# A gated cross-attention and expert kernel: the vector work of GpSimd (POOL) in another order

## The chip, the cores and the metric

The kernel runs on one core of one Trainium2 chip. The metric is the device time of one execution in microseconds (us), as the median of several runs. The engines are named as in the profile: PE is TensorE, DVE is VectorE, ACT is ScalarE, POOL is GpSimd, SP is SyncE (which here only issues transfers). Each engine works through its own list of instructions in order and stops at a semaphore that has not reached its count.

## The reference

```python
x = x + tanh(g_xattn[0]) * xattn(layernorm(x), ctx_768, Wq, Wk, Wv, Wo, bo)   # 8 batches x 512 tokens x 256, 4 heads
x = x + tanh(g_ffn[0]) * ffn(layernorm(x), router_..., expert_..., w1, b1, w2, b2)

def ffn(x, ...):                        # 4096 tokens, 8 experts, 1024 hidden, top 2
    logits = ln(x) @ router_w.T + router_b
    topw, topi = top_k(softmax(logits), 2)
    gates = ... topw / sum(topw) at topi
    ys = for each expert: gelu(ln_e(x) @ W1.T + B1) @ W2.T + B2
    return sum over experts of gates * ys
```

The kernel sends each token only to its two experts: it writes the normalised rows of a token into a table in HBM, sorted by expert, and later reads them back in tiles of 256 rows.

## The kernel before

**Stages.** Up to about 340 us of the span the kernel works through 8 batches of attention, 39 us each; the rest is 36 tiles of expert work. Nothing of the expert part is touched.

**A batch of attention** has 16 units (4 heads x 4 blocks of 128 queries), about 2.4 us each. In each unit PE transposes the probabilities (L1145), computes the scores of two units ahead, and weighs the values of the unit before (`weigh`, L1059). Between these stand `side` steps, named by the table `UNIT_OF`, which gives each its unit. Some of them belong to the next batch of attention: `xT0`, `xT1` (units 2 and 3, the transposed normalised x), `k0` to `v1`, with `q0` at unit 7. Others finish the batch before: `oT`, `out0`, `out1` (units 2.5 and 3.5), `zT0`, `zT1` (units 9.5 and 10, the transposed normalised z), `logits` at unit 12 (the router's product) and `prefix` at unit 14 (the counts that give each row its place in the table). In this text "batch b" is the loop's b: in it, batch b's attention runs while batch b - 1 is finished and batch b + 1 is prepared.

**Precision by two parts.** Products take their operands as a high part in float16 and a low part, the rest. For xT and zT, ACT writes the high part (L847) and a float32 copy (L851), and POOL computes the low part from them (`turned_low`, L741). `NEEDS = {"q0": "xT1", "logits": "zT1", "out0": "oT1"}` makes PE wait ahead of `q0` for the low part of xT1 and ahead of `logits` for that of zT1; as PE is in order, all behind them waits too.

**POOL's other work in a batch:** `ctx_low` (L695, low part of the next context, after ACT's L838 of unit 0), `residual` (L700, adds the output bias to x2; DVE's `out0` at L1472 waits for it), `w1_scale` twice (L722) and `w1_low` twice (L717) for two pieces of the experts' first weights, `scale_of_z` (L709 to L712, after DVE's statistics of units 3 and 4, L1366 and L1371), `scale_of_x` (L688 to L691, after DVE's statistics of units 6 to 9, L1354 and L1359), and `scatter` (L733): 8 indirect DMAs that send the rows of batch b - 2 to the table, 4 for each of a token's two experts. POOL spends about a microsecond on the issue of each.

POOL's order is the order in which its `batch` is written. `scale_of_x(b + 2)` runs in batches 0 to 5, `scatter(b - 2)` in batches 2 to 7. The lines that set the waits in question are these:

```python
def scale_of_x(b):                       # L683
    pool.wait_ge(ln_stats, b + 1)        # from DVE L1359
def scatter(b, choices=(0, 1)):          # rows_ready comes from DVE's places, L1457, after prefix
    pool.wait_ge(rows_ready, b + 1)
def side(step, b, par):                  # PE
    if step.needs:
        pe.wait_ge(turned_lo if from_turned else side_done, count)
```

Of the kernel before, what the change touches and what calls it, by code (L numbers as in the profile page):

```python
# [38 lines left out]
def build(nc, x, ctxT, g_xattn, g_ffn, WqT, WkT, WvT, WoT, bo, rls, rlb, rwT, rb, els, elb, w1T, b1, w2T, b2, out):  # L39
    B, S, D = x.shape  # L40
# [33 lines left out]
    with ExitStack() as stack:  # L74
# [4 lines left out]
        def sem(name):  # L79
            return stack.enter_context(nc.semaphore(name))  # L80
# [168 lines left out]
        rows_ready, rows_sent, gates_written = sem("rows_ready"), sem("rows_sent"), sem("gates_written")  # L249
# [53 lines left out]
        def numbered(names, n0, turned0, own0, hi0, kinds=TURNED, banks=2):  # L303


            steps, turned, own, hi, at = [], turned0, own0, hi0, {}
            for i, name in enumerate(names):
                is_turned = name.rstrip("01") in kinds
                before = steps[i - banks] if i >= banks else None
                bank_before = (side_done, own0 - 1 + i)  # L310
                if before:
                    bank_before = (side_done, before.k + 1) if not before.turned else (turned_lo, before.k + 1) if n0 == 0 else (turned_copied, before.k - 1)
                elif n0 == 0:
                    bank_before = (side_done, 0)
                at[name] = (is_turned, (turned if is_turned else own) + 1)
                steps.append(Step(name, is_turned, i % banks, n0 + i, turned if is_turned else own, hi, bank_before, at.get(NEEDS.get(name))))
                turned += is_turned
                own += not is_turned
                hi += not is_turned and name.rstrip("01") not in ("out", "logits", "prefix")
            return steps  # L320
# [6 lines left out]
        def steps_of(b):  # L327


            if isinstance(b, int) and b == 0:  # L330
                return numbered(PRE, 8, 2, 6, 6)
            names = POST if isinstance(b, int) and b == B - 1 else BOTH
            return numbered(names, b * 16, b * 4, b * 12, b * 8 + 4)
# [10 lines left out]
        def settle(eng):  # L344


            eng.sem_inc(settled, 1)
# [69 lines left out]
        def w1_pieces(b):  # L417

            return range(4) if b == 0 else range(2 * b + 2, min(2 * b + 4, PIECES))
# [27 lines left out]
        def rows_sent_by(b):  # L447

            return b * (2 * NT_TOK * 16) + 16
# [205 lines left out]
        def _(pool):  # L655
# [27 lines left out]
            def scale_of_x(b):  # L683

                pool.wait_ge(ln_stats, b + 1)
                settle(pool)
                wait(pool, ln_done, b)
                pool.tensor_tensor(rs[:, 10, :], mv[:, 0, :, 0], minus[:, :], ALU.mult)  # L688
                link(ln_step, b * X_STEPS + 1, pool.tensor_scalar(rs[:, 0, :], mv[:, 0, :, 1], LN_EPS, None, ALU.add))
                link(ln_step, b * X_STEPS + 2, pool.tensor_tensor(rs[:, 1, :], rs[:, 0, :], half[:, :], ALU.pow))  # L690
                pool.tensor_tensor(rs[:, 11, :], rs[:, 10, :], rs[:, 1, :], ALU.mult).then_inc(x_scale_ready, 1)  # L691

            def ctx_low(b):
                pool.wait_ge(ctx_hi_done, b + 1)
                pool.tensor_tensor(ctx_lo[0:KVP], ctx_in[0:KVP], ctx_hi[0:KVP], ALU.subtract).then_inc(ctx_lo_done, 1)  # L695

            def residual(b):

                pool.wait_ge(xres_loaded, 16 * (b + 1))
                pool.tensor_tensor(x2, x2, tanh_bo[:, :].unsqueeze(1).to_broadcast([P, NT_TOK, D]), ALU.add).then_inc(res_ready, 1)  # L700

            def scale_of_z(b):


                pool.wait_ge(z_stats, b + 1)
                settle(pool)
                c = b * Z_STEPS
                var = mv[:, 1, :, 1]
                pool.tensor_tensor(rs[:, 8, :], mv[:, 1, :, 0], minus[:, :], ALU.mult)  # L709
                link(z_step, c + 1, pool.tensor_scalar(rs[:, 2, :], var, 1.0 + LN2_EPS, LN_EPS * LN2_EPS, ALU.mult, ALU.add))  # L710
                link(z_step, c + 2, pool.tensor_tensor(rs[:, 7, :], rs[:, 2, :], half[:, :], ALU.pow))
                pool.tensor_tensor(rs[:, 9, :], rs[:, 8, :], rs[:, 7, :], ALU.mult).then_inc(z_scale_ready, 1)  # L712

            def w1_low(n, s):
                cols = slice(n * H, (n + 1) * H) if isinstance(n, int) else bass.ds(n * H, H)
                pool.wait_ge(stage_hi, n + 1)
                pool.tensor_tensor(w1_lo[:, cols], stage[s][:, :], w1_hi[:, cols], ALU.subtract).then_inc(stage_lo, 1)  # L717

            def w1_scale(n, s):

                pool.wait_ge(stage_in[s], (n // 2 + 1) * 16)
                pool.tensor_scalar(stage[s][:, :], stage[s][:, :], W_SCALE, None, ALU.mult).then_inc(stage_scaled, 1)  # L722

            def scatter(b, choices=(0, 1)):

                if 0 in choices:
                    pool.wait_ge(rows_ready, b + 1)
                    pool.wait_ge(gates_written, b + 1)
                    pool.wait_ge(rows_sent, rows_sent_by(b))
                    settle(pool)  # L730
                for k in choices:
                    for j in range(NT_TOK):
                        pool.indirect_dma_start(rows_dram[:, :], bass.IndirectOffsetOnAxis(ap=slot_i[b % 2][:, k, j:j + 1], axis=0),  # L733
                                                rows_w[b % 2][:, j, :], None).then_inc(rows_sent, 16)

            def turned_low(step):

                dst_hi, dst_lo = {"xT": (xT_hi, xT_lo), "zT": (zrT_hi, zrT_lo)}[step.kind]
                pool.wait_ge(turned_hi, step.k + 1)
                pool.wait_ge(turned_copied, step.k - 1)  # L740
                pool.tensor_tensor(dst_lo[:, step.half, :], turned[step.half], dst_hi[:, step.half, :], ALU.subtract).then_inc(turned_lo, 1)  # L741
# [5 lines left out]
            scale_of_x(1)  # L747

            def batch(b, par):
                final = b == B - 1  # L750
                if not final:
                    ctx_low(b + 1)
                    if b == 0:
                        pool.wait_ge(gates_done, 1)
                        residual(0)
                    if b > 1:
                        residual(b - 1)
                else:
                    residual(b - 1)
                    scatter(b - 2, (0,))  # L760
                for n in w1_pieces(b)[:2]:
                    w1_scale(n, n % 2)
                if b > 0:
                    scale_of_z(b - 1)
                for step in steps_of(b):
                    if step.kind == "xT":
                        turned_low(step)
                if final:
                    scatter(b - 2, (1,))
                for n in w1_pieces(b)[:2]:  # L770
                    w1_low(n, n % 2)
                if b == B - 2:
                    pool.wait_ge(pv_mm, b * UNITS)
                    pool.memset(v_last[:, :, :, HD:HDS], 1.0).then_inc(values_one, 1)
                for n in w1_pieces(b)[2:]:
                    w1_scale(n, n % 2)
                for step in steps_of(b):
                    if step.kind == "zT":
                        turned_low(step)
                if b + X_AHEAD < B:  # L780
                    scale_of_x(b + X_AHEAD)
                for n in w1_pieces(b)[2:]:
                    w1_low(n, n % 2)
                if b > 1 and not final:
                    scatter(b - 2)

            over_batches(pool, batch)
            residual(B - 1)
            scatter(B - 2)
# [1084 lines left out]
```

## Time and profile before

| | |
|---|---|
| median of 3 runs | 759.29 us (759.21 to 760.83) |
| the profiled execution's own time | 760.34 us |
| its span, first to last instruction | 758.6 us |
| busy: PE, DVE, ACT, POOL | 705.3, 590.3, 451.9, 359.1 us |
| mean granted clock of TensorE | 0.992 of full |
| one batch of attention (batches 2 to 5) | 39.05 us |

The span is some 1.7 us shorter than the execution's time. The share of busy time of an engine is a mean over both parts of the kernel; for the attention part it is the stretches of one batch each that tell. In the timeline, rows merge neighbouring instructions of one line, and the idle time of the engine ahead of a row stands in brackets with what ended it.

### The profile page before, as it was taken

The page shows a single profiled execution, that of the slowest core. Times are in us where ns is not written, and L with a number is a line of the kernel's source. Part 1 is how long each engine was busy: PE and PEld are TensorE (multiplying, and loading weights), DVE is VectorE, ACT ScalarE, POOL GpSimd, SP SyncE. Part 2 cuts the span into 40 slices and gives each one's busy share as a digit, 9 for nine tenths or more (in the row PEclk, how much of TensorE's full clock was granted, in tenths as well). Part 3 has the DMA queues.
Part 4 walks back from the last instruction along what each step waited for, and adds up shares of the span by engine and source line. Part 5 has one row for each costly group of instructions (what it writes and reads, how often), then busy time and mean ns, then how long its engine had stood idle before and what let it go on. Part 6 is the DMA issues. An engine that isn't in the chain of part 4 may idle for free.

```text
span 758.6 us, 22693 instructions
## 1 busy us (share of the span) xinstructions
PE 705.3 (93%) x7282; PEld 593.1 (78%) x7283; DVE 590.3 (78%) x1423; ACT 451.9 (60%) x913; POOL 359.1 (47%) x297
## 2 busy tenths in 40 slices
PE   8778989898989899979999999999899999999994
PEld 6646676766666667878889989888889888889884
DVE  5788898989898988987678787777677767777763
ACT  3769888888888888877655533433434323333421
POOL 3487546777778686545226413322223053322333
PEclk9999999999999999989999999999999999999998
DMA  8754443636372727775235523345333843323313
GB/s 216 218 117 129 130 117 97 205 89 212 86 216 65 210 71 210 216 237 162 44 50 171 97 41 58 49 105 154 100 44 52 257 60 52 50 48 42 56 18 39
DMA packets 69300, 86.98 MB, mean 115 GB/s; under 512 B 7776, under 2 KB 62304, under 8 KB 69024
## 3 DMA queue, kind: packets, MB, share of 16 engines
q1 hardware_dynamic: 55696, 67.63, 31.8%
q0 software_dynamic: 13520, 18.23, 14.5%
q8 instruction: 52, 0.85, 0.5%
q14 instruction: 32, 0.26, 0.1%
HBM read 44.25 MB, written 29.00 MB: 97 GB/s over the span
## 4 chain that ended last, share of the span: by engine, by line
PE 51%; DVE 16%; ACT 9%; issue 9%; POOL 7%; DMA 5%; DVEq 1%; SPq 0%; ACTq 0%; POOLq 0%
PE psum L1059 46%; DVE neg_max L1661 3%; DVE arena L1531 2%; POOL arena L741 2%; ACT arena L910 2%; DMA rows_r<-expert_rows 2%; ACT arena L928 2%; PE psum L1082 2%; PE psum L1195 1%; PE psum L1145 1%; POOL expert_rows L733 1%; DMA acc_rows<-v_y,y_idx 1%; DVE arena L1565 1%; DMA out<-v_y,y_idx 1%; DVEq L387 1%
## 5 line engine op out<-in xcount | busy, mean ns | idle before, releaser
L986 ACT ACTIVATE late<-psum,b_s 128x256 f32<-128x256 f32 (+1 forms) x320 | 125.1, 451 | 140.3 <-PE psum L1059 140.2
L1059 PE MATMUL psum<-arena,late 128*128 x1728 | 194.6, 273 | 0.7 <-issue 0.4
L1059 PE MATMUL psum<-v_z,w_hi 128*128 128x256 f16 (+1 forms) x1248 | 186.3, 262 | 4.3 <-DVE v_z L1695 4.0
L1059 PEld LDWEIGHTS psum<-arena,late 128*128 128x128 f16 x1728 | 168.8, 98 | 20.6 <-issue 1.4
L1059 PE MATMUL psum<-v_z,w_lo 128*128 128x256 f16 x496 | 135.2, 273 | 0.0
L804 POOL DMA_INDIRECT acc_rows<-v_y,y_idx x40 | 65.1, 1627 | 148.1 <-DVE v_y L1742 124.1
L1059 PEld LDWEIGHTS psum<-v_z,w_hi 128*128 x1248 | 116.1, 98 | 17.7 <-issue 6.2
L1716 DVE TENSOR_TENSOR late<-late 128x512 f16<-128x512 f32 x144 | 98.8, 693 | 8.3 <-ACT late L999 4.5
L804 POOL DMA_INDIRECT out<-v_y,y_idx x30 | 47.5, 1585 | 111.4 <-DVE v_y L1742 67.3
L910 ACT ACTIVATE arena<-psum,neg_max 128x512 f32<-128x512 f32 x128 | 88.5, 692 | 12.4 <-DVE neg_max L1661 12.4
L1661 DVE TENSOR_REDUCE neg_max<-psum 128x1 f32<-128x512 f32 x128 | 87.0, 681 | 3.9 <-PE psum L1059 2.9
L1531 DVE TENSOR_TENSOR arena<-psum,arena 128x512 f16<-128x512 f32 x112 | 76.6, 684 | 15.1 <-ACT arena L928 14.7
L1145 PE MATMUL psum<-ident,arena 128*128 128x128 f32 x512 | 80.7, 280 | 6.3 <-ACT arena L910 6.1
L928 ACT ACTIVATE arena<-psum 128x512 f16<-128x512 f32 (+1 forms) x128 | 77.3, 604 | 6.0 <-PE psum L1145 5.8
L1059 PE MATMUL psum<-arena 128*128 128x512 f16 x256 | 76.0, 379 | 0.8 <-DMA arena<-arena 0.8
L914 ACT ACTIVATE v_z<-v_z 128x512 f16<-128x512 f32 x35 | 22.0, 629 | 83.3 <-DVE v_z L1686 83.3
L1714 DVE CAST late<-late 128x512 f16<-128x512 f32 x108 | 46.4, 430 | 24.6 <-ACT late L986 20.3
L1145 PEld LDWEIGHTS psum<-ident,arena 128*128 128x128 f32 x512 | 55.2, 141 | 9.8 <-ACT arena L910 6.9
L1059 PEld LDWEIGHTS psum<-v_z,w_lo 128*128 x496 | 48.5, 98 | 5.7
L1686 DVE TENSOR_SCALAR v_z<-psum,els_s,elb_s 128x256 f32<-128x256 f32 (+1 forms) x80 | 37.3, 512 | 18.7 <-issue 17.1
L1059 PEld LDWEIGHTS psum<-v_y,arena 128*128 128x128 f16 (+1 forms) x704 | 40.8, 118 | 12.7 <-DVE arena L1531 6.6
L722 POOL TENSOR_SCALAR stage<-stage 128x1024 f32<-128x1024 f32 x16 | 44.7, 2802 | 4.2 <-DMA stage<-in_w1T 3.6
(242 smaller groups left out, 1179.8 us busy)
## 6 DMA issues: line engine op xcount, KB each, us to landing
arena<-arena SPq DMA_DIRECT2D x92, 128.0 KB, 2.4
rows_r<-expert_rows SPq DMA_DIRECT2D x32, 260.0 KB
stage<-in_w1T SPq DMA_DIRECT2D x16, 512.0 KB, 6.1
arena<-in_x SPq DMA_DIRECT2D x8, 512.0 KB, 4.2
late<-in_x SPq DMA_DIRECT2D x8, 512.0 KB, 4.9
late<-in_w2T SPq DMA_DIRECT2D x8, 512.0 KB, 5.5
acc_rows<-late SPq DMA_DIRECT2D x8, 512.0 KB, 3.2
stage<-in_w2T SPq DMA_DIRECT2D x8, 512.0 KB, 6.3
```

The lines of the kernel that those rows point to most:

```text
L722: pool.tensor_scalar(stage[s][:, :], stage[s][:, :], W_SCALE, None, ALU.mult).then_inc(stage_scaled, 1)
L804: pool.indirect_dma_start(to, bass.IndirectOffsetOnAxis(ap=y_idx[par][:, s:s + 1], axis=0), y_out[par][:, s, :], None, compute_op=ALU.add) ...
L910: act.activation(prob[t], bank_s[t], ACT.Exp, bias=neg_max[:, t:t + 1]).then_inc(exp_done, 1)
L928: act.activation(pT[t] if final else pT_hi[t], bank_t[t], ACT.Copy).then_inc(pT_hi_done, 1)
L986: last = act.activation(hid[:, m, cols], bank_h[m][:, cols], ACT.Gelu, bias=b1_s[:, bass.ds(e * HC + 2 * m + i, 1)], scale=1.0 / W_SCALE)
L1059: last = pe.matmul(dst, a, b_, start=start and i == 0, stop=stop and i == len(pairs) - 1)
L1145: last = pe.transpose(bank_t[t][:, k * P:(k + 1) * P], prob[t][:, k * P:(k + 1) * P], ident[:, :])
L1531: v.tensor_tensor(pT_lo[t], bank_t[t], pT_hi[t], ALU.subtract).then_inc(pT_lo_done, 1)
L1661: v.tensor_reduce(neg_max[:, t:t + 1], bank_s[t], AX.X, ALU.max, negate=True).then_inc(max_done, 1)
L1686: last = v.tensor_scalar(z_aff[:, c, s * wide:(s + 1) * wide], bank[:, c * TILE + s * wide:c * TILE + (s + 1) * wide], els_s[:, col], elb_ ...
L1714: v.tensor_copy(h_hi[h][:, cols], hid[:, m, :]).then_inc(h_hi_done, 1)
L1716: v.tensor_tensor(h_lo[h][:, cols], hid[:, m, :], h_hi[h][:, cols], ALU.subtract).then_inc(h_lo_done, 1)
```

## The change

POOL's `batch` is written in another order; all other engines' lists and all operations stay as they are.

- `residual(b - 1)` stands first in a batch, ahead of `ctx_low`, behind a new wait on `rows_ready` (the places of batch b - 2 are known, unit 14 of batch b - 1).
- The low parts of xT0 and xT1 stand between and behind the two `w1_scale`, and so ahead of `scale_of_z`; they stood behind it.
- The low parts of zT0 and zT1 stand behind `scale_of_x`, and behind the first four of the eight sends; they stood ahead of both. The other four sends follow them.

```diff
             def batch(b, par):
-                final = b == B - 1
-                if not final:
+                final, pieces = b == B - 1, w1_pieces(b)
+                if b > 1:
+                    pool.wait_ge(rows_ready, b - 1)
+                    residual(b - 1)
+                if final:
+                    scatter(b - 2, (0,))
+                else:
                     ctx_low(b + 1)
                     if b == 0:
                         pool.wait_ge(gates_done, 1)
                         residual(0)
-                    if b > 1:
-                        residual(b - 1)
-                else:
-                    residual(b - 1)
-                    scatter(b - 2, (0,))
-                for n in w1_pieces(b)[:2]:
-                    w1_scale(n, n % 2)
+                xT, zT = ([step for step in steps_of(b) if step.kind == kind] for kind in ("xT", "zT"))
+                for n in range(2):
+                    if not final:
+                        w1_scale(pieces[n], n)
+                        turned_low(xT[n])
                 if b > 0:
                     scale_of_z(b - 1)
-                for step in steps_of(b):
-                    if step.kind == "xT":
-                        turned_low(step)
                 if final:
                     scatter(b - 2, (1,))
...
-                for step in steps_of(b):
-                    if step.kind == "zT":
-                        turned_low(step)
                 if b + X_AHEAD < B:
                     scale_of_x(b + X_AHEAD)
-                for n in w1_pieces(b)[2:]:
+                if b > 1 and not final:
+                    scatter(b - 2, (0,))
+                for step in zT:
+                    turned_low(step)
+                for n in pieces[2:]:
                     w1_low(n, n % 2)
                 if b > 1 and not final:
-                    scatter(b - 2)
+                    scatter(b - 2, (1,))
```

POOL's list at the start of batch 3, the part up to `scale_of_z` (L709 to L712). `late` at L700 is x2, `arena<-rows_r,arena` is the low part of an xT:

```order
+L700 TENSOR_TENSOR late<-late,tanh_bo 128x1024
 L695 TENSOR_TENSOR arena<-arena 96x1024
-L700 TENSOR_TENSOR late<-late,tanh_bo 128x1024
-L722 TENSOR_SCALAR stage<-stage 128x1024 x2
+L722 TENSOR_SCALAR stage<-stage 128x1024
+L741 TENSOR_TENSOR arena<-rows_r,arena 128x512
+L722 TENSOR_SCALAR stage<-stage 128x1024
+L741 TENSOR_TENSOR arena<-rows_r,arena 128x512
 L709 TENSOR_TENSOR rs<-mv,minus 128x4
```

The residual has moved ahead of the context's low part, and the two low parts of x ahead of the scale of z.

POOL's list in the second half of the same batch, right behind that scale. `late<-rows_r,late` is the low part of a zT, for which PE's `logits` waits; L688 to L691 are `scale_of_x`, L733 the sends:

```order
-L741 TENSOR_TENSOR arena<-rows_r,arena 128x512 x2
 L717 TENSOR_TENSOR w_lo<-stage,w_hi 128x1024 x2
-L741 TENSOR_TENSOR late<-rows_r,late 128x512 x2
 L688 TENSOR_TENSOR rs<-mv,minus 128x4
 L689 TENSOR_SCALAR rs<-mv 128x4
 L690 TENSOR_TENSOR rs<-rs,half 128x4
 L691 TENSOR_TENSOR rs<-rs 128x4
-L733 DMA expert_rows<-rows_w,slot_i 35072x260 x8
+L733 DMA expert_rows<-rows_w,slot_i 35072x260 x4
+L741 TENSOR_TENSOR late<-rows_r,late 128x512 x2
+L733 DMA expert_rows<-rows_w,slot_i 35072x260 x4
```

The two low parts of z now have the four instructions of `scale_of_x` and four sends ahead of them.

## Rows read from the trace of the kernel before

**Rows 1.** Busy time of each engine in one stretch, batch 3 of the attention.

```profile
core 0: us, PE busy (x) PEld busy (x) DVE busy (x) ACT busy (x) POOL busy (x), PEclk, DMA share, GB/s
143.50:182.50 39.00, 35.41 (x424) 26.60 (x423) 34.65 (x86) 33.62 (x64) 29.86 (x27) 1.00 0.51 147
```

**Rows 2.** Waits of 104.5 to 299.7 us, batches 2 to 6: total, times, longest.

```profile
PE psum L1059 <- DVE arena L1531: 5.5, 9, 0.7
...
PE psum L1059 <- DVE hot L1441: 3.8, 5, 0.8
PE psum L1059 <- POOL arena L741: 3.7, 5, 0.8
...
DVE late L1472 <- POOL late L700: 3.4, 4, 1.0
...
PE psum L1082 <- DVE late L1671: 2.7, 5, 0.5
```

**Rows 3.** Timeline of PE, batch 4: start, length, instructions, idle before.

```profile
201.51 1.46 PE L1059 MATMUL psum<-arena,wqo 128*128 128x512 f16 x6 [0.75 <-POOL arena L741]
...
213.37 0.17 PE L1059 MATMUL psum<-rw_hi,late 128*128 128x8 f16 x1
```

**Rows 4.** Timeline of POOL, batch 4.

```profile
186.27 2.16 POOL L695 TENSOR_TENSOR arena<-arena 96x1024 f16<-96x1024 f32 x1
188.36 2.38 POOL L700 TENSOR_TENSOR late<-late,tanh_bo 128x1024 f32<-128x1024 f32 x1
190.83 5.52 POOL L722 TENSOR_SCALAR stage<-stage 128x1024 f32<-128x1024 f32 x2
197.08 0.20 POOL L709 TENSOR_TENSOR rs<-mv,minus 128x4 f32<-128x4 f32 x1 [0.72 <-DVE mv L1371]
...
199.09 2.27 POOL L741 TENSOR_TENSOR arena<-rows_r,arena 128x512 f16<-128x512 f32 x2
...
209.38 1.16 POOL L741 TENSOR_TENSOR late<-rows_r,late 128x512 f16<-128x512 f32 x1 [3.83 <-ACT rows_r L851]
211.42 1.15 POOL L741 TENSOR_TENSOR late<-rows_r,late 128x512 f16<-128x512 f32 x1 [0.88 <-ACT rows_r L851]
212.53 0.20 POOL L688 TENSOR_TENSOR rs<-mv,minus 128x4 f32<-128x4 f32 x1
...
214.44 0.20 POOL L691 TENSOR_TENSOR rs<-rs 128x4 f32<-128x4 f32 x1 [0.18 <-POOL rs L690]
215.62 1.11 POOL L733 DMA_INDIRECT expert_rows<-rows_b,slot_i  x1 [0.98 <-issue]
...
220.84 0.96 POOL L733 DMA_INDIRECT expert_rows<-rows_b,slot_i  x1 [0.30 <-issue]
```

**Rows 5.** Timeline of DVE, batch 4.

```profile
182.69 0.17 DVE L1457 CAST slot_i<-slot_f 128x8 int32<-128x8 f32 x1
...
210.02 0.38 DVE L1359 BATCH_NORM_AGGREGATE mv<-stats 128x2 f32<-128x6 f32 x4 [0.16 <-DVE stats L1354]
```

**Rows 6.** Timeline of PE, then stretches with PEclk, end of the attention.

```profile
335.41 0.17 PE L1059 MATMUL psum<-hot,before 128*128 128x8 f16 x1 [2.53 <-DVE hot L1441]
...
337.40:338.00 0.60, 0.60 (x6) 0.60 (x4) 0.45 (x3) 0.19 (x2) 0.00 (x0) 0.56 0.00 0
...
342.00:344.00 2.00, 1.68 (x8) 1.70 (x9) 2.00 (x4) 0.93 (x2) 1.84 (x1) 0.50 0.43 94
```

**Rows 7.** Timeline of DVE, then PE, batch 1.

```profile
92.90 0.38 DVE L1359 BATCH_NORM_AGGREGATE mv<-stats 128x2 f32<-128x6 f32 x4 [0.16 <-DVE stats L1354]
...
96.25 0.17 PE L1059 MATMUL psum<-rw_hi,late 128*128 128x8 f16 x1
```

**Rows 8.** Timeline of POOL, batch 6, then the slowest send at the end of the attention.

```profile
283.58 0.13 POOL L774 MEMSET v_y<- 128x16 f32 x1
287.49 1.16 POOL L741 TENSOR_TENSOR late<-rows_r,late 128x512 f16<-128x512 f32 x1 [3.77 <-ACT rows_r L851]
...
342.16 1.98 POOL L733 DMA_INDIRECT expert_rows<-rows_b,slot_i  x1 [0.31 <-issue]
```

More of the change, by code:

```diff
@@ L755, in batch @@
                         residual(0)
-                    if b > 1:
-                        residual(b - 1)
-                else:
-                    residual(b - 1)
-                    scatter(b - 2, (0,))
-                for n in w1_pieces(b)[:2]:
-                    w1_scale(n, n % 2)
+                xT, zT = ([step for step in steps_of(b) if step.kind == kind] for kind in ("xT", "zT"))
[3 more added lines that the diff above has]
+                        turned_low(xT[n])
                 if b > 0:
                     scale_of_z(b - 1)
-                for step in steps_of(b):
-                    if step.kind == "xT":
-                        turned_low(step)
                 if final:
                     scatter(b - 2, (1,))
-                for n in w1_pieces(b)[:2]:
+                for n in pieces[:2]:
                     w1_low(n, n % 2)
@@ L774, in batch @@
                     pool.memset(v_last[:, :, :, HD:HDS], 1.0).then_inc(values_one, 1)
-                for n in w1_pieces(b)[2:]:
+                for n in pieces[2:]:
                     w1_scale(n, n % 2)
-                for step in steps_of(b):
-                    if step.kind == "zT":
-                        turned_low(step)
                 if b + X_AHEAD < B:
                     scale_of_x(b + X_AHEAD)
-                for n in w1_pieces(b)[2:]:
+                if b > 1 and not final:
+                    scatter(b - 2, (0,))
+                for step in zT:
+                    turned_low(step)
+                for n in pieces[2:]:
                     w1_low(n, n % 2)
                 if b > 1 and not final:
-                    scatter(b - 2)
+                    scatter(b - 2, (1,))
             over_batches(pool, batch)
```

## The prediction

> **What bounds the kernel now.** The change touches only the attention part, so I read that part batch by batch, first the busy time by stretch [rows 1]. In 39.0 us PE is busy 35.4, DVE 34.7 and ACT 33.6: no engine is full, three are nearly so, and PE's idle 3.6 us are short waits in a chain that runs through all three. POOL, at 30 us, is no bound by its amount of work; what counts is when its results come. The waits by pair say for whom it is late [rows 2]: PE at L1059 waited five times for a low part from L741 (3.7 us over five batches), and DVE four times at `out0` for the residual (3.4 us). The timelines then give the places. PE stands 0.75 us ahead of `q0` for xT1's low part [rows 3], which POOL computes from 199.09 to 201.36, behind a `scale_of_z` that had itself waited for DVE [rows 4]. And `logits` starts at 213.37 with no wait at all [rows 3], because the low part of zT1 was ready at 211.42 + 1.15 = 212.57 [rows 4]: a margin of 0.8 us only. The reader should keep that margin in mind, as the change spends it.
>
> **x's low parts ahead of `scale_of_z`.** The guard of batch 4 opens when the places are known, at 182.69 + 0.17 = 182.86 [rows 5]. Then come residual (2.38), ctx_low (2.16), a scaling (5.52 / 2 = 2.76), a low part (2.27 / 2 = 1.14), a scaling and a low part [rows 4]: together 12.3 us, so about 195.5 with the hand-overs. PE wants the result at 201.51 - 0.75 = 200.76 [rows 3]. The wait of 0.75 us goes, with 5 us to spare. `scale_of_z` starts when DVE's statistics come, at 197.08 after 0.72 us of idle [rows 4], so it isn't delayed. What is late next behind `q0`: ACT's copy and DVE's low part of q follow from it, and PE's later waits hang on these two, so they move with it. I take the whole 0.75 as gained, in batches 1 to 6.
>
> **Residual first, guarded.** It now ends near 185.3 instead of 188.36 + 2.38 = 190.74 [rows 4], so DVE's 3.4 / 4 = 0.85 us at `out0` [rows 2] go. I cost that at nothing: from batch 1 to batch 4, of which only batch 3 has that wait, the aggregate moves by 210.02 - 92.90 = 3 x 39.04 us [rows 5, 7]; from batch 4 to 6, which both have it, zT0's low part moves by 287.49 - 209.38 = 2 x 39.05 us [rows 4, 8]. DVE catches up within the batch whether it waits or not. The guard delays nobody: behind it on POOL stand ctx_low, wanted at unit 5, and a scaling, wanted at unit 4, and both come earlier than before. Were this cover gone, the price would be the 0.85 us per batch again.
>
> **z's low parts behind `scale_of_x` and four sends.** This is the large term. In batch 4 `scale_of_x` cannot start before DVE's last aggregate has ended, 210.02 + 0.38 = 210.40 [rows 5], plus a hand-over of 0.15 us (that from the end of xT1's low part, 201.36, to `q0`, 201.51 [rows 3, 4]): 210.55. From its first to its last instruction it takes 214.64 - 212.53 = 2.11 us: 212.66. Then the first send comes after 0.98 us at most, or after 0.30 as between sends; and four sends take 220.84 - 215.62 = 5.22 us [rows 4]: they end at 218.2 to 218.9. The two low parts take 2.27 and the hand-over to PE 0.15: PE can begin `logits` at 220.6 to 221.3, where it began at 213.37. **The new wait is 7.2 to 7.9 us; I take 7.8**, as the 0.98 was seen in this very place. That `q0` comes 0.75 us earlier doesn't help: the aggregate and `logits` move with it alike. Behind `logits` on PE stand all of `weigh`, the transposes and the scores, so ACT and DVE run out of work within a unit. It happens where both `scale_of_x` and sends are there, **in batches 2, 3, 4 and 5**.
>
> **What the stall gives back.** DVE reaches the router's work with nothing older in front of it, so PE's 3.8 / 5 = 0.76 us at `prefix` [rows 2] shrink, by 0.4 in my estimate, as the chain through DVE's routing stays. At most all later waits of a batch go: (5.5 + 3.8 + 2.7) / 5 = 2.4 us [rows 2].
>
> **What the clock takes.** The trace has one thin stretch of PE: 2.53 us idle at the end of the attention. Some 2 us later the granted clock is at 0.50 of full, 1.2 instead of 2.4 GHz, from about 337.4 to at least 344.0, with PE busy nearly all the time [rows 6]. A standstill of 7.8 us is three times as long, so I expect the lower level after each of the four. Its bounds: nothing, if PE finds the clock still up, or 6.6 us of work at half speed, 3.3 us lost. I take 2.3 lost, between the two and nearer to the row, of which the follow-up waits absorb 1.4, since beside a slow PE neither DVE nor ACT is late: 0.9 net, with the 0.4 above in it. I count it in all four batches. The Trainium skill, page TensorE: Matmul & The Clock Gate, section HAM oscillation, tells of a loop in which each wait sends the array back to the lower clock, so that every round starts cold. The trace agrees as far as it goes: one long wait, one fall to 0.50. By that rule all four batches pay, and longer waits pay no less.
>
> **Batches 1 and 6, 0 and 7.** Batch 1 has `scale_of_x` but no sends: the aggregate ends at 93.28 [rows 7]; 93.28 + 0.15 + 2.11 + 2.27 + 0.15 = 97.96 against 96.25 is a wait of 1.7 us; less 0.75 and 0.4 it is +0.5. Batch 6 has sends but no `scale_of_x`: its memset began at 283.58 behind w1_low, and now begins up to 2.27 us sooner, as xT's low parts stand earlier. Four sends from there, 5.22 + 0.98 us, end by 287.5 to 289.8, where ACT hands over zT0 at 287.49 [rows 8] and zT1 two microseconds later. At the early end there is no wait; at the late end 289.8 + 2.27 + 0.15 = 292.2 stands against 213.37 + 2 x 39.05 = 291.5 for `logits`, a wait of 0.7 us; I take none: -0.75. Batch 0: xT1's low part still comes behind both scalings. Batch 7: the order is the same but for a guard that opens about when the residual began before. Nothing for both.
>
> **Sum.** 4 x (7.8 - 0.75 + 0.9) + 0.5 - 0.75 = 31.6 us. On the profiled execution's own 760.34 us that is 791.9; that execution lay 1.05 us above the median of the runs shown, so on the 759.29 us it is **791 us**. Low end: 4 x (7.2 - 0.75 - 1.0), no fall of the clock and 1.0 us given back, is 21.8, so 781. High end: 4 x (7.9 - 0.75 + 3.3) + 0.5 is 42.3, so 801.6; it needs the longest fall and nothing absorbed. I take 782 to 800.
>
> **Rivals.**
> (a) *The sends fit in ahead of `logits`; faster.* Then the 0.75 us at `q0` is all that is left, six times: 759.3 - 4.5 = 755. For it: POOL stands idle for 3.83 us ahead of zT0's low part in batch 4 [rows 4], and in batch 6 the sends do fit. Against it: in batches 2 to 5 they stand behind `scale_of_x`, which is bound to DVE's units 6 to 9. It decides at an aggregate that ends 7 us ahead of today's 210.40. Chance 0.04.
> (b) *The stall comes, but much is made up.* If all 2.4 us of later waits vanish and the clock holds, a batch costs 7.8 - 0.75 - 2.4 = 4.65 us: 759.3 + 18.6 = 778. Against it: 0.75 and 2.4 are nearly all of PE's idle 3.6 us [rows 1], and a chain through three engines never lost all of it. Chance 0.07.
> (c) *Longer still, by slower sends.* One at the end of the attention took 1.98 us instead of 0.96 [rows 8]. Four such ahead of z's low parts add 4 us per batch: 791 + 16 = 807. Against it: all sends of batch 4 went at 0.96 to 1.11. Chance 0.06.
> (d) *Nothing that can be measured.* It needs (a) without its gain at `q0`: 759. Chance 0.02.
>
> **How the numbers follow.** The forecast, slower by four standstills, has 0.81 and spans 782 to 800. (a) to (d) hold 0.19 together, so this is also the range. About 0.2% (1.5 us) is what a measurement of this kernel can tell from no change. Faster: 0.04, by (a). Within 0.2%: 0.02, by (d). Slower: 0.94.
>
> **What the profile after would show.** PE's timeline: no wait at `q0`; a wait of 7.2 to 7.9 us at `logits`, put down to POOL's L741 on `late`, in batches 2 to 5, one of about 1.7 in batch 1, none in batch 6. POOL's: L688 to L691 first, then four L733, two L741, four L733, without idle time between. Batches 2 to 5 near 47 us instead of 39.05. PEclk at 0.50 for some microseconds behind each standstill. DVE: no wait at L1472 for L700. The expert part unchanged. The forecast is wrong if `scale_of_x` starts well ahead of DVE's unit 9, if `logits` doesn't wait for zT1's low part, or, in size, if the clock stays at 1.00 (then about 785).

## The result and the profile after

| | before | after |
|---|---|---|
| median | 759.25 us (758.91 to 760.83, 4 runs) | 793.12 us (791.93 to 794.65, 4 runs) |
| ratio, 95% interval | | 1.0443 (1.0416 to 1.047) |
| span of the profiled execution | 758.6 us | 790.3 us |
| mean granted clock of TensorE | 0.992 | 0.967 |

The change makes the kernel 34 us slower, by 4.4%. The forecast was 791 us, within 782 to 800.

The timeline of PE in the changed kernel, the start of `logits` in batches 1 to 6 (lines are one further down than before, so L1060 is L1059 of before; the brackets hold PE's wait):

```profile
96.93 0.17 PE L1060 MATMUL psum<-rw_hi,late 128*128 128x8 f16 x1 [1.52 <-POOL late L741]
...
142.23 0.17 PE L1060 MATMUL psum<-rw_hi,late 128*128 128x8 f16 x1 [7.33 <-POOL late L741]
...
189.19 0.17 PE L1060 MATMUL psum<-rw_hi,late 128*128 128x8 f16 x1 [7.18 <-POOL late L741]
...
236.88 0.17 PE L1060 MATMUL psum<-rw_hi,late 128*128 128x8 f16 x1 [7.50 <-POOL late L741]
...
284.29 0.17 PE L1060 MATMUL psum<-rw_hi,late 128*128 128x8 f16 x1 [7.18 <-POOL late L741]
...
324.39 0.17 PE L1060 MATMUL psum<-rw_hi,late 128*128 128x8 f16 x1
```

In [rows 3] `logits` had no wait. Now it stands four times for 7.2 to 7.5 us, once for 1.5 in batch 1, and not at all in batch 6. The wait at `q0` of [rows 3] is gone in batches 1 to 6; the one of 0.4 us in batch 0 is as before. POOL's timeline of batch 4 answers to [rows 4], with DVE's aggregate of [rows 5] first:

```profile
225.87 0.38 DVE L1360 BATCH_NORM_AGGREGATE mv<-stats 128x2 f32<-128x6 f32 x4 [0.16 <-DVE stats L1355]
```

```profile
226.43 0.20 POOL L688 TENSOR_TENSOR rs<-mv,minus 128x4 f32<-128x4 f32 x1 [6.37 <-DVE mv L1360]
...
228.34 0.20 POOL L691 TENSOR_TENSOR rs<-rs 128x4 f32<-128x4 f32 x1 [0.18 <-POOL rs L690]
229.53 1.11 POOL L733 DMA_INDIRECT expert_rows<-rows_b,slot_i  x1 [0.99 <-issue]
...
233.48 0.96 POOL L733 DMA_INDIRECT expert_rows<-rows_b,slot_i  x1 [0.30 <-issue]
234.46 2.27 POOL L741 TENSOR_TENSOR late<-rows_r,late 128x512 f16<-128x512 f32 x2
```

The reader should see that POOL is idle for 6.37 us ahead of L688, waiting for DVE, and only then starts what PE is waiting for: 2.1 us of `scale_of_x`, 1.0 of start-up, 4.9 of sends, 2.3 of low parts. The granted clock around that standstill, by stretches of two microseconds (columns as in [rows 1]):

```profile
232.00:234.00 2.00, 0.00 (x0) 0.00 (x0) 0.00 (x0) 0.00 (x0) 1.48 (x2) 0.56 1.00 386
234.00:236.00 2.00, 0.00 (x0) 0.00 (x0) 0.00 (x0) 0.00 (x0) 1.98 (x3) 0.50 0.70 249
236.00:238.00 2.00, 1.12 (x34) 1.15 (x35) 0.27 (x2) 0.00 (x0) 1.72 (x2) 0.50 0.00 0
238.00:240.00 2.00, 2.00 (x14) 1.39 (x12) 0.68 (x4) 0.60 (x1) 1.50 (x2) 0.50 0.35 123
240.00:242.00 2.00, 2.00 (x11) 1.40 (x10) 1.76 (x6) 0.00 (x0) 1.40 (x2) 0.50 0.25 85
242.00:244.00 2.00, 2.00 (x33) 1.60 (x31) 1.86 (x9) 1.33 (x3) 0.00 (x0) 0.88 0.19 67
```

PE, DVE and ACT are all at 0.00 from 232 to 236; the clock falls to 1.2 GHz within the standstill and is back at about 242.5. Of the 10.2 us at the lower level some 5.6 lie behind 236.88, where PE is at work: 2.8 us lost. In batches 2, 3 and 5 the lower level goes on for 4.7, 5.5 and 6.0 us behind the start of `logits`.

**Where the time went.** `scale_of_z` (L709) starts once per batch and marks the batches. Before, it starts at 79.95, 119.00, 158.04, 197.08, 236.15, 275.18 and 314.26; after, at 79.87, 119.35, 166.47, 213.83, 261.57, 309.00 and 347.15.

| part | before | after | difference |
|---|---|---|---|
| batch 1 | 39.05 | 39.48 | +0.4 |
| batches 2 to 5 | 156.18 | 189.65 | +33.5 |
| batch 6 | 39.08 | 38.15 | -0.9 |
| from batch 7's `scale_of_z` to the end | 444.34 | 443.15 | -1.2 |

Less 0.1 us at the start this is the 31.7 us between the spans. The medians lie 33.9 us apart, as the profiled execution before was 1.1 us above its median and the changed kernel's 1.1 below.

### The profile page after: what moved, and what is told of

Read it like the earlier page. It is cut to its first block, busy times and chain, and to the rows that moved or that the text cites. A ratio compares the mean times of both kernels' runs of the same rounds, so it can differ in the third digit from the quotient of the medians.

```text
span 790.3 us, 22699 instructions
## 1 busy us (share of the span) xinstructions
PE 716.0 (91%) x7282; PEld 600.7 (76%) x7283; DVE 592.2 (75%) x1423; ACT 451.4 (57%) x913; POOL 359.8 (46%) x297
## 4 chain that ended last, share of the span: by engine, by line
PE 57%; DVE 11%; issue 9%; ACT 8%; POOL 6%; DMA 6%; DVEq 1%; SPq 1%; ACTq 0%; POOLq 0%
PE psum L1060 51%; PE psum L1146 3%; DMA rows_r<-expert_rows 2%; POOL expert_rows L733 2%; PE psum L1083 2%; ACT arena L911 2%; PE psum L1196 1%; ACT arena L929 1%; POOL late L741 1%; DVE neg_max L1662 1%; POOL rs L690 1%; DMA arena<-arena 1%; DMA out<-v_y,y_idx 1%; DMA acc_rows<-v_y,y_idx 1%; DVE arena L1566 1%
## 5 line engine op out<-in xcount | busy, mean ns | idle before, releaser
L1060 PE MATMUL psum<-arena,late 128*128 x1728 | 194.6, 273 | 0.7 <-issue 0.4
L1060 PE MATMUL psum<-v_z,w_hi 128*128 128x256 f16 (+1 forms) x1248 | 186.1, 262 | 4.1 <-DVE v_z L1696 3.7
L1060 PEld LDWEIGHTS psum<-arena,late 128*128 128x128 f16 x1728 | 168.8, 98 | 20.6 <-issue 1.2
L1060 PE MATMUL psum<-v_z,w_lo 128*128 128x256 f16 x496 | 135.2, 273 | 0.0
L1060 PEld LDWEIGHTS psum<-v_z,w_hi 128*128 x1248 | 116.1, 98 | 17.4 <-issue 6.2
L1146 PE MATMUL psum<-ident,arena 128*128 128x128 f32 x512 | 84.8, 291 | 9.7 <-ACT arena L911 9.1
L1532 DVE TENSOR_TENSOR arena<-psum,arena 128x512 f16<-128x512 f32 x112 | 76.7, 685 | 17.0 <-ACT arena L929 16.5
L1060 PE MATMUL psum<-arena 128*128 128x512 f16 x256 | 79.1, 393 | 1.7 <-DMA arena<-arena 1.7
L1146 PEld LDWEIGHTS psum<-ident,arena 128*128 128x128 f32 x512 | 58.2, 147 | 14.1 <-ACT arena L911 10.8
L1060 PEld LDWEIGHTS psum<-v_z,w_lo 128*128 x496 | 48.5, 98 | 5.7
L1060 PEld LDWEIGHTS psum<-v_y,arena 128*128 128x128 f16 (+1 forms) x704 | 40.9, 118 | 10.5 <-DVE arena L1532 4.3
```

Source lines behind the costliest of these rows:

```text
L1060: last = pe.matmul(dst, a, b_, start=start and i == 0, stop=stop and i == len(pairs) - 1)
L1146: last = pe.transpose(bank_t[t][:, k * P:(k + 1) * P], prob[t][:, k * P:(k + 1) * P], ident[:, :])
L1532: v.tensor_tensor(pT_lo[t], bank_t[t], pT_hi[t], ALU.subtract).then_inc(pT_lo_done, 1)
```

## The experiments

All were timed beside runs of the kernel before on the same chip (medians of 760.2 to 761.5 us there, 759.25 beside the changed kernel); across experiments a difference of one or two microseconds between medians says little, and the ratios and the batches of the profiles are the better measure. Edits are shown against the changed kernel unless said.

**1. Each half alone.** First the first half: z's low parts, `scale_of_x` and the sends stand as before.

```diff
-                if b + X_AHEAD < B:
-                    scale_of_x(b + X_AHEAD)
-                if b > 1 and not final:
-                    scatter(b - 2, (0,))
                 for step in zT:
                     turned_low(step)
+                if b + X_AHEAD < B:
+                    scale_of_x(b + X_AHEAD)
...
-                    scatter(b - 2, (1,))
+                    scatter(b - 2)
```

> Only the first half of the change: residual first behind its guard, x's low parts between the scalings; z's low parts, scale_of_x and all eight sends stand as before. Theory 1 (the time is lost only where z's low parts come late for logits, and the 0.75 us at q0 are a true gain): PE has no wait of note at logits, none for POOL at q0, 759.3 - 6 x 0.75 = 754.8 us. Theory 2 (the guard or the early residual costs by itself, or DVE and ACT take the 0.75 us back): 759 or more, with the period of a batch at 39.0 us.

Measured: 753.91 us, ratio 0.991 (0.9895 to 0.9926). Batches 1 to 6 take 228.9 us instead of 234.3. So the first half is a gain of some 6 us, more than the 4.5 expected. Then the second half, as an edit of the kernel before:

```diff
-                for step in steps_of(b):
-                    if step.kind == "zT":
-                        turned_low(step)
                 if b + X_AHEAD < B:
                     scale_of_x(b + X_AHEAD)
+                if b > 1 and not final:
+                    scatter(b - 2, (0,))
+                for step in steps_of(b):
+                    if step.kind == "zT":
+                        turned_low(step)
...
-                    scatter(b - 2)
+                    scatter(b - 2, (1,))
```

> Only the second half of the change: z's low parts behind scale_of_x and four sends; the residual and x's low parts stand as before. Theory 1: four waits at logits of 7.2 to 7.5 us and one of 1.5, the wait of 0.75 us at q0 stays or shrinks (a batch that follows a standstill may give it back), so 793.1 + 4.5 = 797.6 us or up to 3 us less. Theory 2 (part of the loss comes from the first half): clearly under 793 us.

Measured: 801.08 us, ratio 1.0536 (1.0517 to 1.0555), 3.5 us more than expected. The loss sits wholly in the second half, and the first half takes 8 us off it (7 by the ratios). Two things made up the excess in its profile. Batch 1 took 41.93 us, since behind its wait of 1.53 us the clock fell; in the changed kernel behind 1.52 us it had not. And batch 6 took 42.45 us, with one small operation of DVE that lasted 2.61 us; experiment 5 shows why.

**2. Is it the sends, or what stands ahead of them?** `sends_in_gap` puts `scale_of_x` behind z's low parts and leaves four sends ahead of them.

```diff
-                if b + X_AHEAD < B:
-                    scale_of_x(b + X_AHEAD)
                 if b > 1 and not final:
                     scatter(b - 2, (0,))
                 for step in zT:
                     turned_low(step)
+                if b + X_AHEAD < B:
+                    scale_of_x(b + X_AHEAD)
```

> The changed kernel with scale_of_x moved behind z's low parts: four sends, z's low parts, scale_of_x, four sends. POOL idles 6.4 us behind w1_low in the changed kernel, and four sends take 4.9. Theory 1 (what makes z's low parts late is that they stand behind scale_of_x, which is bound to DVE's statistics of unit 9; the sends alone fit): no wait at logits, or under 0.5 us, 754 to 756 us. Rival (sends ahead of z's low parts cost PE their own 5 us wherever they stand): a wait of 3 to 5 us in batches 2 to 6, 775 us or more.

Measured: 754.53 us, ratio 0.992 (0.9905 to 0.9936). POOL's timeline, batch 4:

```profile
200.55 1.10 POOL L733 DMA_INDIRECT expert_rows<-rows_b,slot_i  x1 [0.17 <-issue]
...
204.49 0.96 POOL L733 DMA_INDIRECT expert_rows<-rows_b,slot_i  x1 [0.31 <-issue]
205.54 1.16 POOL L741 TENSOR_TENSOR late<-rows_r,late 128x512 f16<-128x512 f32 x1
207.57 1.15 POOL L741 TENSOR_TENSOR late<-rows_r,late 128x512 f16<-128x512 f32 x1 [0.87 <-ACT rows_r L852]
208.68 0.20 POOL L688 TENSOR_TENSOR rs<-mv,minus 128x4 f32<-128x4 f32 x1
```

The same four sends lie in POOL's idle time, and the second low part waits for ACT (0.87), not for them; `logits` starts at 209.52 without a wait. So four sends ahead of z's low parts cost nothing. What costs is `scale_of_x` ahead of both, as it ties them to DVE's unit 9: only behind it do the sends lengthen the wait.

`sends_behind` leaves `scale_of_x` ahead of z's low parts and moves all eight sends behind them.

```diff
                 if b + X_AHEAD < B:
                     scale_of_x(b + X_AHEAD)
-                if b > 1 and not final:
-                    scatter(b - 2, (0,))
                 for step in zT:
                     turned_low(step)
...
-                    scatter(b - 2, (1,))
+                    scatter(b - 2)
```

> The changed kernel with all eight sends behind z's low parts, which still stand behind scale_of_x. Theory 1: the wait at logits is 1.5 us in batches 1 to 5 as it is in batch 1 of the changed kernel, so five times 1.5 less what later waits give back (0.4 each), 754.8 + 5.5 = 760.3 us, and the granted clock stays at 1.00 through the attention. Rival (scale_of_x alone already makes the long standstill, by a wait of several microseconds for DVE): 775 us or more.

Measured: 767.97 us, ratio 1.0098 (1.0081 to 1.0115). The waits were as expected, 1.52 to 1.78 us, but the time was 7.7 us over what I expected, and the clock did not stay at 1.00. The stretches of batch 3, where `logits` started at 180.19:

```profile
180.00:182.00 2.00, 1.81 (x41) 1.61 (x42) 0.89 (x5) 0.18 (x2) 1.53 (x3) 0.89 1.06 305
182.00:184.00 2.00, 2.00 (x9) 1.18 (x8) 1.21 (x5) 0.52 (x1) 1.54 (x2) 0.50 0.91 344
184.00:186.00 2.00, 2.00 (x24) 1.66 (x22) 1.83 (x10) 0.76 (x2) 1.54 (x2) 0.76 0.42 150
```

A wait of 1.5 us was enough here, and the fall came after it, with PE already at work. It came in all of batches 1 to 5, and a batch took 41.0 us instead of 38.13 in `sends_in_gap`: 2.9 us for a wait of 1.5. In batch 1 POOL's order is the same here as in the changed kernel, and PE was as busy in the 10 us ahead of `logits`, yet there the clock stayed at 1.00. What decides between the two is open.

**3. What the lower clock costs.** `pe_filled` lets PE multiply ones into the bank that `logits` overwrites, while it waits.

```diff
                 wait(pe, *step.bank_before)
+                if kind == "logits" and 1 <= b <= 4:
+                    for _ in range(115):
+                        pe.matmul(dst[:, 0:P], ones[:, :], ones[:, :], start=True, stop=True)
                 if step.needs:
```

> The changed kernel, but PE fills the standstill of batches 2 to 5 with 115 products of 128 columns into the bank that logits then overwrites, some 6.6 of the 7.3 us; nothing else moves. Theory 1 (the wait costs twice, once as time and once by the lower clock behind it): the granted clock stays at 1.00 through batches 2 to 5, a batch takes 38.13 (its period where nothing stalls) + 7.3 - 0.3 = 45.1 us instead of 47.4, and the time is 784 to 788 us. Rival (the lower clock costs nothing, as PE is not the bound behind a standstill): the clock stays up and the time stays at 793 us.

Measured: 786.51 us, ratio 1.0333 (1.0303 to 1.0362). Batch 4 in PE's timeline and in stretches:

```profile
224.81 6.58 PE L1071 MATMUL psum<-ones 128*128 128x128 f16 x115
232.38 0.18 PE L1060 MATMUL psum<-rw_hi,late 128*128 128x8 f16 x1 [0.98 <-POOL late L741]
```

```profile
226.00:232.00 6.00, 5.39 (x97) 5.21 (x94) 0.29 (x1) 0.42 (x1) 5.06 (x6) 1.00 0.95 287
...
234.00:240.00 6.00, 4.99 (x71) 3.71 (x70) 5.49 (x21) 4.74 (x11) 2.66 (x3) 1.00 0.27 94
```

`logits` starts as late as before, 7.6 us behind the end of PE's own work in this batch and 7.4 on average, but the clock stays at 1.00, and batches 2 to 5 take 45.2 us each (180.9 in four) instead of 47.4. So the lower clock costs 2.2 us per standstill. The wait costs the rest, nearly in full: 45.2 - 38.1 = 7.1 of these 7.4 us.

`behind_filled` does the same in the short wait of `sends_behind`, with 25 products instead of 115, in batches 1 to 5 (`b <= 4`).

> The kernel with all eight sends behind z's low parts (768.0 us), and 25 products of 128 columns, about 1.4 us, on PE in the short wait at logits of batches 1 to 5. Theory 1 (of the 2.9 us that a wait of 1.5 us cost there, the lower clock took more than half): the clock stays at 1.00, a batch takes 38.13 + 1.2 = 39.3 us instead of 41.0, 760 us in all. Rival (the 41.0 us come from something else behind logits, the clock only falls along with it): 767 to 769 us.

Measured: 762.01 us, ratio 1.0012 (0.9995 to 1.003), 6 us less than without the products. The clock stayed at 1.00 through batches 1 to 6, and batches 2 to 5 took 39.5 us each. The fall of the clock was the larger part of what that short wait had cost: 1.5 of the 2.9 us, by 41.0 against 39.5.

**4. The number of sends, and what the gain hangs on.** `two_sends` issues two of the sends ahead of z's low parts and six behind (`scatter` given a range of tiles):

```diff
-                    scatter(b - 2, (0,))
+                    scatter(b - 2, (0,), range(2))
...
+                    scatter(b - 2, (0,), range(2, NT_TOK))
                     scatter(b - 2, (1,))
```

> The changed kernel with two sends ahead of z's low parts instead of four, six behind. Theory 1 (each send ahead adds its issue time to the wait, 1.26 us): the wait at logits is 7.3 - 2.5 = 4.8 us, the clock still falls each time, and the time is 793.1 - 4 x 2.5 = 783 us. Rival (a part of the long standstill is made up, so fewer sends save less): 786 us or more.

Measured: 782.92 us, ratio 1.0297 (1.0267 to 1.0327), with waits of 4.66 to 4.96 us and the clock at 0.50 behind each. Each send behind `scale_of_x` adds its 1.26 us to the wait. A batch takes 44.3 us instead of 47.4, so the long standstill had nothing made up that a shorter one hasn't. The batch gains 3.1 us for a wait that is 2.5 shorter: behind `logits` the clock was low for 4.2 us on average, against 5.4 in the changed kernel, and 1.2 us at half speed are the other 0.6. That the time met the 783 expected is in part luck, as the kernel before took 1.3 us more on this chip.

`x_low_only` is the kernel before with nothing but x's low parts moved:

```diff
-                for n in w1_pieces(b)[:2]:
-                    w1_scale(n, n % 2)
+                xT = [step for step in steps_of(b) if step.kind == "xT"]
+                for n in range(2):
+                    if not final:
+                        w1_scale(w1_pieces(b)[n], n)
+                        turned_low(xT[n])
                 if b > 0:
                     scale_of_z(b - 1)
-                for step in steps_of(b):
-                    if step.kind == "xT":
-                        turned_low(step)
```

> The kernel before with only x's low parts moved between the scalings; the residual stands behind ctx_low without a guard. Theory 1 (the gain of the first half, 6 us, is that of q0 alone, and the residual's move brings nothing): 754 to 755 us, as with the whole first half. Rival (the residual has its share, as the 0.85 us of DVE at out0 come to matter once q0 is early): 756 to 758 us, with batches 3 to 6 longer than 1 and 2.

Measured: 755.79 us, ratio 0.9934 (0.9909 to 0.996). By the times alone it can't be told from the first half; the profile tells more. DVE's wait for the residual is all there, as in [rows 2], and yet batches 1 to 6 take 228.8 us, as against 228.9 with the whole first half:

```profile
DVE late L1472 <- POOL late L700: 3.4, 4, 1.0
```

The residual's move brings nothing; the gain is that of x's low parts.

**5. The guard.** `first_no_guard` is the first half without `pool.wait_ge(rows_ready, b - 1)`.

> Only the first half of the change, and that without the guard: residual(b - 1) runs as soon as POOL is through with the sends and x2 is loaded. The first half with its guard took 753.9 us. Theory 1 (the guard only moves POOL's idle time, nobody waits for it): within 1.5 us of that, 752.5 to 755.5, and no DVE operation longer than before. Rival (the guard keeps the residual off DVE's work at unit 14, and so has a worth of its own): 757 us or more, with a longer wait of PE for DVE at prefix than 0.8 us.

Measured: 757.82 us, ratio 0.9954 (0.9937 to 0.9971), against 0.991 with the guard: I had expected no difference. The timeline of DVE, then that of POOL, at the end of batch 1:

```profile
97.93 1.78 DVE L1410 TENSOR_TENSOR tmp<-logit,top 128x32 f32<-128x32 f32 x1
```

```profile
97.31 2.35 POOL L700 TENSOR_TENSOR late<-late,tanh_bo 128x1024 f32<-128x1024 f32 x1
```

DVE's operation takes 0.19 us elsewhere. It began 0.6 us after POOL's residual and ended with it, and PE then waited 2.34 us at `prefix` instead of some 0.8. Batches 1 to 6 take 230.9 us, 2.0 more than with the guard, all of it in batch 1; the rest of the 3.9 us between the medians, which come from two chips, is not shown to be the guard's. The guard was then taken out of the changed kernel, beside the changed kernel itself on one chip.

> The changed kernel without its guard: residual(b - 1) starts as soon as POOL has issued the last send. The run before showed what an unguarded residual can do: DVE's operation of 128 x 32 with two operands in SBUF (L1410, 0.19 us elsewhere) took 1.78 us and ended with POOL's residual. Theory A (while POOL's residual runs, a DVE operation with two SBUF operands stands still, and the router's chain of such operations lies in units 12 and 13, so the guard is what keeps the two apart): such an operation of 1.5 to 2.6 us in batches 1 and 6, where POOL is free early, PE's wait at prefix there near 2.4 instead of 0.8 or less, and in batches 2 to 5 some overlap that the slow clock partly hides; 3 to 8 us more than the changed kernel. Theory B (the long operation in that run was a chance event): no such operation, and the time of the changed kernel within 1.5 us.

> The changed kernel once more, on the chip of the run beside it, so that the two can be compared to a microsecond. Both theories: 793 us against 760 to 761 us of the kernel before there, the wait at logits 7.2 to 7.5 us in batches 2 to 5, and no DVE operation of the router's chain above 0.3 us.

Measured: 806.29 us without the guard (ratio 1.0604, 1.0589 to 1.0618), 794.61 with it (1.0461, 1.0439 to 1.0484). The changed kernel came out near the 793 expected, with waits of 7.18 to 7.48 us at `logits` in batches 2 to 5. The guard is worth 11.7 us here, more than the 3 to 8 expected. Batch 3 without it, by DVE, POOL and PE:

```profile
197.61 2.70 DVE L1412 TENSOR_TENSOR tmp<-logit,top 128x32 f32<-128x32 f32 x1
```

```profile
197.89 2.35 POOL L700 TENSOR_TENSOR late<-late,tanh_bo 128x1024 f32<-128x1024 f32 x1
```

```profile
201.82 0.17 PE L1059 MATMUL psum<-hot,before 128*128 128x8 f16 x1 [2.67 <-DVE hot L1441]
```

The same stands in batches 2 to 6, each time 2.7 to 2.9 us for an operation of 0.2, and PE waits 1.8 to 2.7 us at `prefix`, 11.4 us in five batches, where the changed kernel has no such wait in them. Behind `prefix` the clock falls a second time in batches 3 to 6, for some 3.4 us each; how the 11.7 us divide between the waits and the clock no run separates. By the trace DVE's operation begins 0.3 to 0.5 us ahead of POOL's in these five batches and still ends with it; why it stood from its start is open. In batch 1, where I had expected a full one too, the overlap was short and the operation took 0.99 us. In the changed kernel, with the guard, the same operation takes 0.19 us on average, 0.27 at most. The odd 2.61 us in `second_half` is the same: its kernel has no guard, and there the residual ran from 333.73 to 336.08 beside DVE's L1416, from 333.53 to 336.14.

## Why the prediction was right, and where its terms were off

**What held.** The steps of the large term came as they were put: aggregate, `scale_of_x`, sends, low parts, `logits`; in batches 2 to 5 only; with a short wait in batch 1 (1.52 us against 1.7) and none at `logits` in batch 6. `sends_in_gap` and `two_sends` show the mechanism from both sides. The residual's earlier place was costed at nothing, and `x_low_only` bears that out. One reading behind it was wrong, though: of the three batches between the aggregates of batches 1 and 4 two have DVE's wait for the residual and not one, as batch 4's ends at 190.86, ahead of the aggregate at 210.02. The conclusion stands by the periods: batch 1, with no such wait, takes 39.05 us like the others.

**Terms that were mis-sized.** They nearly cancel, and that the sum of 31.6 us meets the 31.7 between the spans to 0.1 is luck: a batch cost 0.4 us more than forecast, four times, and the part behind the attention 1.2 less. Between the medians it is 33.9.

| term | forecast | measured |
|---|---|---|
| wait at `logits`, batches 2 to 5 | 7.8 | 7.30 (mean of four) |
| gain at `q0` | 0.75 | 0.92 (39.05 to 38.13, `sends_in_gap`) |
| clock, less what is given back | +0.9 | +2.0 (47.41 - 38.13 - 7.30) |
| one such batch | +7.95 | +8.37 |
| batch 1 | +0.5 | +0.4 |
| batch 6 | -0.75 | -0.9 |
| behind the attention | 0 | -1.2 |

- *The wait.* I took four sends with the gap behind the last, 5.22 us. A low part follows the last send without that gap: 233.48 + 0.96 - 229.53 = 4.91 us. The start of the first send also took only 0.68 us in two of the four batches, and PE's own arrival was 0.2 us later against the aggregate.
- *The clock.* The step "I take 2.3 lost, of which the follow-up waits absorb 1.4" failed in both sizes. In batch 4, 5.6 us at half speed are 2.8 us lost, and 47.74 - 38.13 - 7.50 = 2.1 us of them were left in the end, so 0.7 were given back, half of what I had put. The other three batches give 2.3 to 3.0 lost and 1.7 to 2.1 left. PE's waits show the same 0.7: those other than at `logits` sum to 2.1 us per batch, against 2.8 in `sends_in_gap`. The waits at `prefix` went, and those for DVE's L1532 nearly (0.4 us in four batches instead of 4.8), but the transposes waited for ACT instead (4.3 instead of 0.6). `pe_filled` gives 2.2 us for the clock from the other side. The Trainium skill, page TensorE: Matmul & The Clock Gate, section HAM oscillation, has every round of such a loop start cold; the trace agrees, with 0.50 behind all four standstills.
- *The gain at `q0`.* By my count of PE's timeline its waits shrink by 0.79 us per batch only. Where the other 0.13 us come from is open.
- *Behind the attention.* I had expected nothing there. In the changed kernel's profile the clock was low for some 3.4 us at the end of the attention, where [rows 6] show 6.6 or more. The place differs between executions of one kernel: `after_again` was at the lower clock for 6.8 us there, and from batch 7's `scale_of_z` to the next one it took 45.0 us, against 42.4 in the first profile of the changed kernel and 43.2 before. So I take the -1.2 for chance. It may be part of why runs of one kernel spread over 3 us (792.06 at a mean clock of 0.967, 794.19 at 0.960).

**A step that was right for a reason too narrow.** "The guard delays nobody" holds. What the prediction didn't see is that without it the new order would have cost 11.7 us more. I asked who waits behind the guard, and not what the guarded operation does to the engine beside it.

The rivals fell by the same rows: (a), and (d) with it, by the waits at `logits` in batches 2 to 5; (b) by the fall of the clock and by 8.4 us per batch instead of 4.65, with `two_sends` and `pe_filled` behind it; (c) by sends that stayed at 0.96 to 1.16 us.

The version that beats both kernels is the first half alone: 753.91 us, 0.9% under the kernel before. `sends_in_gap` (754.53) and `x_low_only` (755.79) can't be told from it by their times.

## What to carry to other kernels

On an engine that works in order, the place of an instruction is priced by the latest event ahead of it, not by its own length: four sends cost nothing in front of z's low parts, and 5 us each batch behind an operation that waits for a late result. A short wait of PE can cost about twice its length if the clock falls behind it, so the wait to remove is the one at which the whole chain stands. Ahead of an elementwise operation on POOL, look at what VectorE does in that moment, and not only at who needs the result.

## What the hardware did that I had not expected

- A wait of PE of 1.5 us was followed by 3.4 us at the lower clock (`sends_behind`, all of batches 1 to 5), while in the changed kernel's batch 1 the same wait was not, and no trace here shows why. With PE busy in that wait, the clock stayed up (`behind_filled`), and 6 us of 768 came back.
- A DVE operation of 128 x 32 that reads two operands from SBUF took 1.8 to 2.9 us instead of 0.19 while POOL's 128 x 1024 addition ran, and ended with it. The larger DVE operations of 128 x 512 with an operand in PSUM kept their 0.68 us beside that addition. The Trainium skill, GPSIMD Engine Reference, section Specifications, says that GpSimd shares its SBUF interfaces with VectorE, with contention for VectorE's instructions with two SBUF inputs; the trace agrees. In these cases VectorE was the side that stood still, until the other's whole instruction was over. It can be POOL too: in batch 7 of the kernel before, a DVE operation of 128 x 1024 with two SBUF operands (L1565, 1.41 us from 327.29) was under way when the residual began at 327.58, and the residual took 3.35 us instead of 2.37. Sends of POOL beside the same chain didn't do this in the kernel before, whose operations of that chain took 0.19 us on average, 0.24 at most.
